# A down projection turned round: channels fixed, tokens moving, in a vision transformer on one core

## The diff under test

In DN the hidden values (128 x 100 tokens) were the fixed operand and 192 columns of the weights moved: four blocks of tokens, three products each, twelve a unit. Now the weights are the fixed operand and all 394 tokens move: three products into `bank_d[0]` for channels 0 to 127, and two into `bank_d[1]`. The second bank holds channels 128 to 191 in two halves of 64 rows, whose fixed operands are the high part beside the low rest, and the low rest beside the high part again; its two halves have to be added. After the last unit ScalarE copies both banks to SBUF (into two slots of `hid`), and a new step DT turns them to token rows in a bank of the ring, the second with a float32 product by two stacked identities (`both_halves`), which adds the halves. VectorE adds the residual from there. The preparation of the weights, some small tiles of the router that now share memory, and the whole order of steps change with it.

```diff
-    b.S2/2 b.S2/3 U/0 DN/12 b.S2/4 b.S2/5 G/1 SPLIT/0 a.XT2 ROUTE/2 b.PV/0 b.PV/2 a.N1 b.PV/1 ROUTE/3
...
-    SPLIT/12 DN/8 b.XT3 b.MT a.MEAN DN/9 HL a.LN2A RT a.VAR SPLIT/13 ROUTE/0 DN/10 b.S2/0 b.S2/1 ROUTE/1
-    G/0 DN/11
+    ROUTE/2 G/1 b.PV/0 b.PV/2 b.PV/1 a.KV/0 a.XT DN/13 ROUTE/3 b.OT/0 a.XT/1 b.OT/1 SPLIT/0 CT CB/0 U/1
+    CB/1 b.LN2S a.Q/0 a.Q/1 a.XS b.EM a.KV/1 G/2 b.LN2A b.EM_END a.Q/2 U/2 a.DT a.K/0 a.K/1 DN/0 a.K/2
+    SPLIT/1 CB/2 G/3 b.MEAN SPLIT/2 b.DT a.V a.LQ U/3 a.S1/0 DN/1 G/4 b.XT2 b.VAR U/4 CB/3 SPLIT/3
...
+    a.MEAN a.LN2A HL RT DN/11 a.VAR ROUTE/0 b.S2/1 G/0 a.XT2 b.S2/2 U/0 b.S2/3 DN/12 b.S2/4 b.S2/5
+    ROUTE/1 SPLIT/13 a.N1
...
-        wd_high, wd_low = sb("wd_high", [128, UNITS, C], F16), sb("wd_low", [128, UNITS, C], F16)
+        wd = sb("wd", [128, UNITS, 448], F16)
+        wd_high, wd_rest, wd_again, wd_low = wd[:, :, 0:C], wd[:, :, C:256], wd[:, :, 256:320], wd[:, :, 320:448]
+        both_halves = sb("both_halves", [128, 64])
...
+        turned_down = [hid[:, (UNITS - 2 + b) % HID_SLOTS, :, :].rearrange("p x n -> p (x n)").bitcast(F32) for b in range(2)]
...
                 elif later(j):
-                    act.wait_ge(pair_sem["DN"], nth("DN", j - 1, u - HID_SLOTS + UNITS))
+                    if u >= HID_SLOTS - 2:
+                        act.wait_ge(sem["DT"][0], nth("DT", j - 1))
+                        act.wait_ge(sem["DT"][1], nth("DT", j - 1))
+                    else:
+                        act.wait_ge(pair_sem["DN"], nth("DN", j - 1, u - HID_SLOTS + UNITS))
...
+            def down_out(j, u, k):
+                if u < UNITS - 1:
+                    return
+                act.wait_ge(pair_sem["DN"], nth("DN", j, u))
+                for b in range(2):
+                    nc.scalar.activation(turned_down[b][:, 0:FT], bank_d[b][:, 0:FT], ACT.Copy
+                                         ).then_inc(pair_sem["down"], 1)
...
+            for full, high, low, rest, _ in down_pieces:
+                link(nc.vector.tensor_copy(high, full))
+                link(nc.vector.tensor_tensor(low, full[:, :, 0:128], high[:, :, 0:128], ALU.subtract))
+                link(nc.vector.tensor_tensor(rest, full[:, :, 128:C], high[:, :, 128:C], ALU.subtract))
...
+            link(nc.vector.tensor_copy(wd_again, wd_high[:, :, 128:C]))
+            link(nc.vector.tensor_tensor(both_halves[:, :], ident32[:, 0:64], ident32[:, 64:128], ALU.add))
...
-            def result(j, u, k):
-                if u < UNITS - 1:
-                    return
-                dve.wait_ge(pair_sem["DN"], nth("DN", j, u))
+            def result(j, a, k):
+                dve.wait_ge(sem["DT"][a], nth("DT", j))
                 if later(j):
 
                     dve.wait_ge(pair_sem["stored"], 16 * j)
-                for a in range(2):
-                    nc.vector.tensor_tensor(res[:, a, :, :], bank_d[a][0:TR, 0:2 * C].rearrange("p (t c) -> p t c", t=2),
-                                            h2[j % 2][a][:, :, :], ALU.add).then_inc(pair_sem["result"], 1)
+                nc.vector.tensor_tensor(res[:, a, :, :], ring_bank(("DT", a, 0))[0:TR, 0:2 * C].rearrange("p (t c) -> p t c", t=2),
+                                        h2[j % 2][a][:, :, :], ALU.add).then_inc(sem["result"][a], 1)
...
                 if u == 0 and later(j):
-                    pe.wait_ge(pair_sem["result"], nth("result", j - 1, 1))
+                    pe.wait_ge(pair_sem["down"], nth("down", j - 1, 1))
...
-                for q in range(4):
-                    a, t = divmod(q, 2)
-                    dst = bank_d[a][0:TR, t * C:(t + 1) * C]
-                    high, low = (hid[0:n, u % HID_SLOTS, x, column(q):column(q) + TR] for x in range(2))
-                    mm(dst, high, wd_high[0:n, m, :], start=u == 0 and t == 0, stop=False)
-                    mm(dst, high, wd_low[0:n, m, :], start=False, stop=False)
-                    last = mm(dst, low, wd_high[0:n, m, :], start=False, stop=u == UNITS - 1 and t == 1)
-                last.then_inc(pair_sem["DN"], 1)
+                high, low = (hid[0:n, u % HID_SLOTS, x, 0:FT] for x in range(2))
+                first, last_unit = u == 0, u == UNITS - 1
+                mm(bank_d[0][:, 0:FT], wd_high[0:n, m, 0:128], high, start=first, stop=False)
+                mm(bank_d[0][:, 0:FT], wd_low[0:n, m, :], high, start=False, stop=False)
+                mm(bank_d[1][:, 0:FT], wd[0:n, m, 128:256], high, start=first, stop=False)
+                mm(bank_d[0][:, 0:FT], wd_high[0:n, m, 0:128], low, start=False, stop=last_unit)
+                mm(bank_d[1][:, 0:FT], wd[0:n, m, 192:320], low, start=False, stop=last_unit
+                   ).then_inc(pair_sem["DN"], 1)
+
+            def turn_down(j, a, k):
+                step = ("DT", a, 0)
+                pe.wait_ge(pair_sem["down"], nth("down", j, 1))
+                if ring_wait(step, j):
+                    pe.wait_ge(ring_reader(step, j), ring_count(step, j))
+                for t in range(2):
+                    n, lo = LIVE[t], column(2 * a + t)
+                    nc.tensor.transpose(ring_bank(step)[0:n, t * C:t * C + 128], turned_down[0][:, lo:lo + n], ident32)
+                    last = mm(ring_bank(step)[0:n, t * C + 128:(t + 1) * C], turned_down[1][:, lo:lo + n], both_halves[:, :],
+                              start=True, stop=True)
+                last.then_inc(sem["DT"][a], 1)
```

More of the change, by code:

```diff
@@ L63 @@
 PE_STAGES = dict(EM=1, MEAN=1, VAR=1, XT=2, Q=3, K=3, V=1, S1=6, MT=1, S2=6, PV=3, OT=2,
-                 XT2=1, KV=2, LQ=1, KVT=1, GW=1, Y=1, XT3=1)
+                 XT2=1, KV=2, LQ=1, KVT=1, GW=1, Y=1, XT3=1, DT=1)
 MADE = dict(variance=2, ln2_rstd=RSQRT_STEPS, ln3_rstd=RSQRT_STEPS, tokens=2, neg_mean=3, rstd=RSQRT_STEPS, normed=1, x_high=1,
@@ L70 @@
             patch_high=1, patch_low=1, h2=1, ln3=6,
-            ln3_high=1, ln3_low=2, x3_turned=1)
+            ln3_high=1, ln3_low=2, x3_turned=1, result=1)
 PAIR = dict(RT=1, CT=1, router=ROUTER_STEPS, router_exp=1, gates_turned=1, gate_rows=1, gate_lows=1, G=14, U=14, DN=14,
-            tanh=14, gated=14, upped=14, hidden=14, hidden_high=14, hidden_low=14, result=2, stored=1)
+            tanh=14, gated=14, upped=14, hidden=14, hidden_high=14, hidden_low=14, down=2, stored=1)
 READ_BY = dict(EM="tokens", MEAN="neg_mean", VAR="variance", XT="x_turned", Q="q_made", K="k_made",
@@ L78 @@
                XT2="x2_turned", KV="kv", LQ="gelu_q", KVT="gelu_kv", GW="kv_proj", Y="h2",
-               XT3="x3_turned", RT="router", CT="gates_turned")
+               XT3="x3_turned", DT="result", RT="router", CT="gates_turned")
 DOUBLE = ("S1", "S2")
@@ L98 @@
 ORDER_OF_STEPS = """
-    b.S2/2 b.S2/3 U/0 DN/12 b.S2/4 b.S2/5 G/1 SPLIT/0 a.XT2 ROUTE/2 b.PV/0 b.PV/2 a.N1 b.PV/1 ROUTE/3
[L100 to L107, removed]
-    SPLIT/12 DN/8 b.XT3 b.MT a.MEAN DN/9 HL a.LN2A RT a.VAR SPLIT/13 ROUTE/0 DN/10 b.S2/0 b.S2/1 ROUTE/1
-    G/0 DN/11
+    ROUTE/2 G/1 b.PV/0 b.PV/2 b.PV/1 a.KV/0 a.XT DN/13 ROUTE/3 b.OT/0 a.XT/1 b.OT/1 SPLIT/0 CT CB/0 U/1
+    CB/1 b.LN2S a.Q/0 a.Q/1 a.XS b.EM a.KV/1 G/2 b.LN2A b.EM_END a.Q/2 U/2 a.DT a.K/0 a.K/1 DN/0 a.K/2
+    SPLIT/1 CB/2 G/3 b.MEAN SPLIT/2 b.DT a.V a.LQ U/3 a.S1/0 DN/1 G/4 b.XT2 b.VAR U/4 CB/3 SPLIT/3
+    a.S1/1 a.KVT G/5 b.KV/0 CB/4 CB/5 SPLIT/4 U/5 b.N1 a.S1/2 b.KV/1 G/6 a.KVM b.LQ SPLIT/5 a.S1/3 b.XT
+    U/6 b.XT/1 a.S1/4 DN/2 G/7 a.S1/5 b.Q/0 SPLIT/6 U/7 b.Q/1 CB/6 DN/3 a.MT b.Q/2 DN/4 b.K/0 a.GW b.K/1
+    G/8 b.K/2 SPLIT/7 CB/7 b.KVT CB/8 b.V CB/9 DN/5 CB/10 U/8 b.S1/0 a.S2/0 DN/6 G/9 b.S1/1 SPLIT/8 U/9
+    b.S1/2 DN/7 a.S2/1 G/10 a.S2/2 SPLIT/9 a.Y U/10 b.KVM b.S1/3 b.XS a.S2/3 DN/8 G/11 a.LN3S b.GW
+    a.PV/0 a.S2/4 U/11 b.S1/4 CB/11 a.S2/5 SPLIT/10 G/12 b.Y SPLIT/11 a.PV/1 a.PV/2 a.LN3A b.LN3S b.S1/5
+    U/12 a.OT/0 a.EM b.MT a.OT/1 b.LN3A G/13 a.LN2S SPLIT/12 a.XT3 a.EM_END U/13 b.S2/0 DN/9 b.XT3 DN/10
+    a.MEAN a.LN2A HL RT DN/11 a.VAR ROUTE/0 b.S2/1 G/0 a.XT2 b.S2/2 U/0 b.S2/3 DN/12 b.S2/4 b.S2/5
+    ROUTE/1 SPLIT/13 a.N1
 """
@@ L134, in steps_before @@
         return []
+    if stage == "DT":
+        return [("DN", UNITS - 1, 0)]
     if stage == "PV":
@@ L263, in vit_tower @@
         res = sb("res", [TR, 2, 2, C])
-        z, ez, s1, score, sf = (sb(n, [TR, 4, EXPERTS]) for n in ("z", "ez", "s1", "score", "sf"))
+        z, score, sf = (sb(n, [TR, 4, EXPERTS]) for n in ("z", "score", "sf"))
+        ez = s1 = z
         psum2 = sb("psum2", [TR, 16, 6])
         gs, rank, keep = (sb(n, [TR, 16]) for n in ("gs", "rank", "keep"))
-        gt, eq, eql, beats = (sb(n, [TR, 4, 4, 4]) for n in ("gt", "eq", "eql", "beats"))
+        gt, eq = (sb(n, [TR, 4, 4, 4]) for n in ("gt", "eq"))
+        eql, beats = eq, gt
         sm, mr = sb("sm", [TR, 4, 20]), sb("mr", [TR, 4, 20])
@@ L389, in vit_tower @@
                 (SPLIT_A, SPLIT, (w_high, w_low), SPLIT_A - AT0)]
-        staged, lo = [], 0
+        staged, down_pieces, lo = [], [], 0
         for place_of in room:
@@ L399, in vit_tower @@
```

(43 more changed lines are left out.)

## The computation

```python
c = (jax.nn.one_hot(idx, E, dtype=w.dtype) * w[..., None]).sum(1)
h = jax.nn.silu(jnp.einsum('th,ehi->tei', x, gWg) + gbg) * (jnp.einsum('th,ehi->tei', x, gWu) + gbu)
out_e = jnp.einsum('tei,eih->teh', h, gWd) + gbd
moe_out = jnp.einsum('te,teh->th', c, out_e)
hs = jax.nn.silu(x @ sWg + sbg) * (x @ sWu + sbu)
shared = hs @ sWd + sbd
return (moe_out + shared).reshape(orig_shape)
...
h = h + _L0_ffn_ref(_layernorm(h, axis=-1), ...)
```

## Baseline

| | before |
|---|---|
| median of 3 runs | 5015.52 us |
| the profiled execution's own time | 5012.88 us |
| its span in the profile | 5011.1 us |
| TensorE products busy (PE) | 4858.5 us, 97% |
| VectorE busy (DVE) | 4372.4 us, 87% |
| ScalarE busy (ACT) | 3327.4 us, 66% |
| GpSimd busy (POOL) | 2713.0 us, 54% |
| granted TensorE clock, mean | 0.992 |
| matrix products | 51968 |

### Profiler output for the unedited kernel

How to read it: one execution, slowest core, us unless ns; L and a number is a source line. 1 busy time by engine, 2 the same in 40 slices (tenths; PEclk the granted TensorE clock), 3 DMA queues, 4 the chain that set the end, 5 groups by cost and what they waited for, 6 DMA issues and landing times.

```text
span 5011.1 us, 143158 instructions
## 1 busy us (share of the span) xinstructions
PE 4858.5 (97%) x51968; PEld 3727.1 (74%) x51968; DVE 4372.4 (87%) x9843; ACT 3327.4 (66%) x6657; POOL 2713.0 (54%) x3556
## 2 busy tenths in 40 slices
PE   2899999999999999999999999999999999999998
PEld 1677777777777777777777777777777777777776
DVE  5688888888888888888888889888889888888886
ACT  1666766667667667667667667667667667666664
POOL 1455555555555555555555555555555555555553
PEclk8899999999999999999999999999999999999999
DMA  2112211212212212212112112121122121122111
GB/s 89 38 50 58 56 48 55 61 46 59 61 45 59 59 47 59 59 47 59 58 48 59 54 52 59 49 57 58 50 58 58 49 58 56 46 58 59 46 45 48
DMA packets 240444, 272.72 MB, mean 54 GB/s; under 512 B 33153, under 2 KB 232584, under 8 KB 239496
## 3 DMA queue, kind: packets, MB, share of 16 engines
q1 hardware_dynamic: 239752, 263.57, 18.2%
HBM read 241.56 MB, written 21.27 MB: 52 GB/s over the span
## 4 chain that ended last, share of the span: by engine, by line
PE 90%; issue 3%; DVE 2%; ACT 2%; DMA 1%; POOLq 1%; SPq 0%; POOL 0%; ACTq 0%; DVEq 0%
PE bank_g L1142 16%; PE bank_u L1142 14%; PE ring L1142 7%; PE bank_d L1418 6%; PE ring L1268 6%; PE bank_d L1419 6%; PE bank_d L1420 6%; PE ring L1226 4%; PE ring L1252 4%; PE ring L1177 3%; PE ring L1198 3%; PE ring L1155 2%; PE ring L1156 2%; PE ring L1157 2%; PE ring L1324 2%
## 5 line engine op out<-in xcount | busy, mean ns | idle before, releaser
L619 POOL TENSOR_TENSOR hid<-ga,hid 128x394 f16<-128x394 f32 (+1 forms) x896 | 871.9, 973 | 902.7 <-ACT hid L804 801.9
L1418 PE MATMUL bank_d<-wd_high,hid 128*100 128x192 f16 (+1 forms) x3584 | 894.0, 249 | 0.0
L1419 PE MATMUL bank_d<-wd_low,hid 128*100 128x192 f16 (+1 forms) x3584 | 882.1, 246 | 0.0
L1420 PE MATMUL bank_d<-wd_high,hid 128*100 128x192 f16 (+1 forms) x3584 | 882.0, 246 | 0.0
L921 DVE TENSOR_REDUCE mx<-ring 100x4 f16<-100x788 f32 x768 | 740.1, 979 | 83.5 <-PE ring L1226 80.3
L1142 PE MATMUL bank_g<-xp,w_high 128*128 128x394 f16 x2688 | 746.4, 332 | 8.5 <-DVE ga L1088 7.7
L1142 PE MATMUL bank_u<-xp,w_high 128*128 128x394 f16 x2688 | 743.1, 331 | 0.5 <-DVE ga L1107 0.4
L692 ACT ACTIVATE probs<-ring 100x800 f32<-100x800 f32 x768 | 613.9, 835 | 193.4 <-PE ring L1252 184.0
L792 ACT ACTIVATE th<-bank_g,half_gbias 128x394 f32<-128x394 f32 (+1 forms) x896 | 523.3, 584 | 241.2 <-PE bank_g L1142 232.3
L1111 DVE SCALAR_TENSOR_TENSOR ga<-th,ga 128x394 f32<-128x394 f32 (+1 forms) x896 | 598.2, 668 | 30.8
L1142 PE MATMUL bank_g<-xp,w_low 128*128 128x394 f16 x1792 | 591.9, 330 | 0.0
(11 more groups left out here) (208 smaller groups left out, 12120.4 us busy)
## 6 DMA issues: line engine op xcount, KB each, us to landing
xin<-in_x SPq DMA_DIRECT2D x128, 600.0 KB, 4.7
cs<-gates_turned SPq DMA_DIRECT2D x512, 147.8 KB, 2.9
cs<-gates_turned SPq DMA_DIRECT2D x512, 98.5 KB, 2.8
cs<-gates_turned SPq DMA_DIRECT2D x512, 49.2 KB, 2.7
out<-res SPq DMA_DIRECT2D x64, 300.0 KB
qs<-mxt SPq DMA_DIRECT2D x256, 2.3 KB
probs<-in_w_split SPq DMA_DIRECT2D x1, 1728.0 KB, 7.4
gates_turned<-ct SPq DMA_DIRECT2D x64, 24.6 KB, 1.5
```

What stands on the lines that cost most here:

```text
L619: nc.gpsimd.tensor_tensor(hid[0:n, u % HID_SLOTS, 1, 0:FT], ub[u % 2][0:n, 0:FT], hid[0:n, u % HID_SLOTS, 0, 0:FT], ALU.subtract).then_inc ...
L1418: mm(dst, high, wd_high[0:n, m, :], start=u == 0 and t == 0, stop=False)
L1419: mm(dst, high, wd_low[0:n, m, :], start=False, stop=False)
L1420: last = mm(dst, low, wd_high[0:n, m, :], start=False, stop=u == UNITS - 1 and t == 1)
```

## On the chip

The edit cost 2.1% of the run time.

The changed kernel takes 5120.79 us (5119.64 to 5125.61, 4 runs) against 5015.67 us: 1.0213 times as long, 95% interval 1.0197 to 1.0229, so 105 us slower. The profiled execution took 5125.61 us, its span is 5122.7 us.

What follows compares the result with a forecast made beforehand. TensorE was taken to bound the kernel: 5015.5 - 143 (down projection) + 52 (turning) + 8 (short waits) + 4 (start and end) = 4936 us. The range was 4900 to 4985 us.

Steps and rivals of the forecast that it cites:

- The down projection's saving: TensorE's down projection: each unit falls from 0.99 to 0.83 us, so 896 units save 143 us.
- The turning: TensorE, once a pair: four float32 turns and four float32 products add 0.7 to 0.9 us, 45 to 58 us in all.
- "5 to 10 us" of short waits: TensorE: some of the gain returns as short waits because VectorE's share rises to about 90%; 8 us in the sum.
- VectorE's work stays nearly the same: VectorE in the steady stretch: almost no work added, its busy share rising from 89% to about 90%.
- the way to the other side: Rival: new order, or ScalarE's copies and VectorE at 90%, costs TensorE 1.8 us a pair; near 5050 us; slower 0.06.
- ScalarE's copies ahead of the softmax exponents: Part of the rival, on ScalarE: two added copies, 527 ns each, 67 us in all, make TensorE wait.
- Filling and draining: Start and end of the kernel: more preparation and a longer final chain cost 3 to 5 us, 4 in the sum.

## Looking back

### Why the prediction was wrong

The prediction was 4936 us, a gain of 80 on 5015.5; the kernel took 5120.8 us and became 105 us slower.

**The main cause.** The new order of steps starts GpSimd's operation for the low part of the patches (128x1200, 2.5 us, once per image) 0.2 to 0.4 us ahead of a VectorE operation that works from SBUF alone: for one image the second normalisation (usually 0.37 us, then 2.52 us), for the other an activation product with two SBUF inputs (0.57 us, then 2.49 us). VectorE stands until GpSimd is through, then empties two banks of the ring late (the PSUM banks that take TensorE's results), and TensorE waits 1.1 us at one place and 0.8 us at the other in every pair, 115 us in all. In the kernel before, the second normalisation started 0.12 us ahead of GpSimd's operation instead of 0.17 us behind it, and was not held. With two waits added on GpSimd that let VectorE go first, and nothing else changed, the kernel took 4974.4 us: the collision costs 146 of the changed kernel's 5121 us. Cutting the GpSimd operation into six pieces without moving it gave 4977.9 us. The same collision is there when the old twelve products run in the new order (5349.2 us; 5185.4 us with the cut), so it comes with the order and not with the form of the down projection.

**The down projection's saving held.** A unit of the down projection (one of 14 in a pair) was put at 0.83 us of TensorE's time against 0.99, and 0.83 is what it takes when nothing comes between. Summed over the steady pairs by the distance between starts, the products into `bank_d` fell from 14.48 to 11.92 us a pair, 2.6 us where 2.2 was forecast (with their small gaps the old unit cost 1.03 us in the mean and the new one 0.85).

**The turning was sized low.** The turning of the sums back to token rows, four float32 turns of 128 columns and four float32 products of 64, was forecast at 0.7 to 0.9 us a pair and takes 1.1: a float32 product of 64 columns runs as two and costs 0.14 us, not 0.06 to 0.11. From the middle of the range that is 0.3 us a pair, 19 us of the whole.

**The step that failed: "5 to 10 us" of short waits, with "VectorE's work stays nearly the same".** The sum put nothing else down for the new order. VectorE's instructions stayed but their durations grew, the normalisation from 492 to 794 ns in the mean and the activation product from 668 to 814: 286 us together. The prediction named the new order, or ScalarE's copies ahead of the softmax exponents and a VectorE at 90%, as the way to the other side, with TensorE waiting 1.8 us more in each pair and 5050 us, and gave it a chance of 0.06. That way came, and larger: the period of a pair rose from 75.69 to 77.33 us although TensorE's work for down projection and turning fell by about 1.5 us, so some 3.1 us of gaps came back. About 2.4 of them are the collision (the period is 74.97 us with GpSimd held back). ScalarE's copies were not it: TensorE's waits for the softmax exponents fell from 23 us in all to 3.

**What is left without the collision.** 4974.4 us is a gain of about 40 us and not of 80. In the steady pairs 0.72 us are gained of the 1.5 that the products give; the rest, 0.8 us a pair or about 50 us, is in more small gaps between TensorE's steps. They are no waits of the kind above, for TensorE is idle 3.5 us in 1000 there and was idle 4.2 before: it is the distances between starts that are 0.1 to 0.3 us above the usual one of their product, 9.8 us a pair in all against 8.7. VectorE is also held up longer beside GpSimd's low parts of the hidden values, 187 us in all against 71, but TensorE's longest wait on VectorE is then 6.4 us in all. Filling and draining takes 7 us more (span less 64 periods: 174 against 167). Why the new order has more of those small gaps was not tested.

**Why the form gave nothing in the old order.** With the old order, and the two turning steps put in by hand, the changed kernel took 5014.0 us, level with before: TensorE was idle 13.4 us in 1000 instead of 4.2, among other things behind ScalarE's `xt`, which now follows the two copies. Conversely the old twelve products in the new order took 5185.4 us even with GpSimd's operation in six pieces, 207 us more than the new form with the same cut. In that kernel VectorE waits 159 us in all for the last unit's sums, 2.5 us a pair, before it can go on to the router's gates, and TensorE waits 83 us for the gates; in the changed kernel the wait for the gates is 4 us. The form and an order that fits it belong together; whether another place of the turning steps in the old order would bring the gain was not tried.

The Trainium skill, page "SBUF — State Buffer", section "Who interferes with whom", says that VectorE and GpSimd share a second pair of SBUF ports which is held for a whole instruction, that a VectorE operation needs it when it has two SBUF inputs (beside a GpSimd operation that reads SBUF) or runs in a two-port mode, and that who issues first blocks the other. These traces agree in each point that they can show: the held operations are a product of two SBUF inputs and a scalar operation from SBUF to SBUF, they start behind GpSimd's operation and end 0.12 and 0.43 us after it, operations that read PSUM ran beside it at 0.55 and 0.62 us, and changing only who goes first took 146 us off. The other way round shows too, and is small: started 0.12 us behind a normalisation, GpSimd's operation takes 2.57 us, and 2.47 at its other place in the pair.

### What to carry to other kernels

When an order of steps changes, the durations read from the old trace hold only as long as the same pairs of GpSimd and VectorE operations meet: list the long GpSimd operations (here one of 2.5 us) and ask what VectorE does from SBUF alone in the microseconds after each starts. Here 0.3 us decided it: the same normalisation ran free when it started 0.12 us ahead of GpSimd's operation and took 2.5 us when it started 0.17 us behind. A mean that grows while the median stands still is the sign; look at shortest, median and longest of that line and at what GpSimd runs beside the longest. If GpSimd has slack (here it was busy 52%), a wait that lets VectorE go first was the better of the two cures tried (146 us off against 143), and cutting the operation is only second, since it cost 56 us in the kernel where little collided (34 us of held up VectorE time).

### What the runs showed of the hardware

- The hold lasts until GpSimd's instruction ends, and the held VectorE operation ends a little after it: a 0.37 us normalisation, 0.17 us behind the start of an operation of 2.58 us, took 2.52 us and ended 0.12 us after it; a 0.57 us product of two SBUF inputs ended 0.43 us after it, whether it had started 0.4 us (2.49 us long) or 1.9 us (1.13 us long) behind. The normalisation took at most 1.03 us in the stretch looked at once the pieces were 0.56 us long (what is left there runs mostly beside the low parts of the hidden values, 0.94 us each).
- One GpSimd subtraction over 128x1200 took 2.5 us; six over 128x200, back to back, took mostly 0.52 us each from start to start, and 3.2 to 3.6 us in all.
- A float32 turn of 128 columns cost TensorE 0.13 us and a float32 product of 64 columns 0.14 us, so half the columns saved nothing.
